# Down weights from split scales, low parts on GpSimd and a stacked low-rank product in a two-layer kernel

## What was changed

The fp16 scales of the down weights are split into two bf16 parts on GpSimd in the index stage, written to DRAM and broadcast from there as `gsh` and `gsl`. GpSimd makes `Wdh` and `Wdl` as two products of integers and a scale part; the rounding on ScalarE and `wtmp` are gone. `inter` lies in two SBUF buffers instead of one PSUM bank, and its low part is made by GpSimd, but for the last step. The low-rank factors are loaded three times, stacked to 96 rows of high and low parts (split on GpSimd), multiplied in fp32r, and VectorE adds the product from PSUM to `Wf`, in steps 3 to 6, with squares in steps 5 to 8. The second token tile's down products of steps 0 to 7 lie in steps 6 to 10. The constant rows of `ks` are filled by a DMA of ScalarE's queue. `wo` is loaded after the last down weight, into room that `gsl` had.

```diff
-    gsc = sb(ctx, "gsc", [P, FM, D], F16)
+    gsh = sb(ctx, "gsh", [P, FM, D], BF16)
...
+    scales_dram = nc.dram_tensor("scales", (2, FM, D), BF16, kind="Internal").ap()
...
-    Wf = sb(l1w, "Wf", [P, KT, D])
+    low_scales = ExitStack()
+    gsl = sb(low_scales, "gsl", [P, FM, D], BF16)
+    low_scales.close()
     wo = sb(l1w, "wo", [P, KT, D])
     bo_b = sb(l1w, "bo_b", [P, D])
+    colnorm = sb(l1w, "colnorm", [P, D])
+    Wf = sb(l1w, "Wf", [P, KT, D])
...
-    wtmp = [sb(ffn, f"wtmp{i}", [P, D]) for i in range(2)]
+    inter = [sb(ffn, f"inter{i}", [P, TOK]) for i in range(2)]
     Wdh = sb(ffn, "Wdh", [P, FM, D], F32R)
+    la_parts, lb_parts = (sb(ffn, f"{name}_parts", [3 * R, D], F32R) for name in ("la", "lb"))
+    kones_r = sb(ffn, "kones_r", [P, 2, S], F32R)
...
-    LATE_STEPS = (6, 7, 8)
+    LATE_DOWNS = {6: (0, 1), 7: (2,), 8: (3, 4), 9: (5,), 10: (6, 7)}
     LORA_STEPS = (2, 3, 4, 5)
-    LORA_ADDS = (3, 5, 7, 9)
-    LORA_SQUARES = (5, 7, 9, LAST)
+    LORA_ADDS = (3, 4, 5, 6)
+    LORA_SQUARES = (5, 6, 7, 8)
     KEY_ONES_STEP = 6
...
-            pe.wait_ge(sem("weight_lo"), m + 1)
+            pe.wait_ge(sem("down_weight"), m + 1)
...
-            pe.wait_ge(sem("BA_out"), KT)
-        for m in late_downs(step):
+            pe.wait_ge(sem("effW"), KT)
+        for m in LATE_DOWNS[step]:
             tensor_down(m, 1)
...
-                pe.wait_ge(sem("lora"), 32)
+                pe.wait_ge(sem("lora_parts"), 4)
             else:
-                pe.wait_ge(sem("BA_out"), k)
-            pe.matmul(PS[:, LORAB, :], la[:, k * P:(k + 1) * P], lb[:], start=True, stop=True).then_inc(sem("BA"), 1)
+                pe.wait_ge(sem("effW"), k)
+            pe.matmul(PS[:, LORAB, :], la_parts[:, k * P:(k + 1) * P], lb_parts[:], start=True, stop=True).then_inc(sem("BA"), 1)
 
         for m in range(FM):
             products(m, 0)
             products(m, 1)
             if m >= DOWN_LAG:
                 tensor_down(m - DOWN_LAG, 0)
-            if m in LATE_STEPS:
+            if m in LATE_DOWNS:
                 tensor_late_downs(m)
...
-        for m in range(2 * len(LATE_STEPS), FM - DOWN_LAG):
-            tensor_down(m, 1)
...
+            act.wait_ge(sem("scale_parts"), 2)
+            act.dma_start(scales_dram.rearrange("b m n -> m b n"), scale_parts[:]).then_inc(sem("scales"), 16)
...
-        def weight_hi(m):
-            act.wait_ge(sem("weight"), m + 1)
-            act.activation(Wdh[:, m, :], wtmp[m % 2][:], ACT.Copy).then_inc(sem("weight_hi"), 1)
...
-            act.activation(inth[:, s, :], inter, ACT.Copy).then_inc(sem("inter_hi"), 1)
+            act.activation(inth[:, s, :], inter[s % 2][:], ACT.Copy).then_inc(sem("inter_hi"), 1)
...
-        def lora_out(k):
-            act.wait_ge(sem("BA"), k + 1)
-            act.activation(sq[:, k, :], PS[:, LORAB, :], ACT.Copy).then_inc(sem("BA_out"), 1)
-
-
         def lora_square(k):
             act.wait_ge(sem("effW"), k + 1)
             act.activation(sq[:, k, :], Wf[:, k, :], ACT.Square).then_inc(sem("effW2"), 1)
 
         def key_ones():
             act.wait_ge(sem("tables2"), 48)
-            act.wait_ge(sem("ks_zero"), 1)
-            act.activation(ks[96:100], kones[96:100].unsqueeze(1).broadcast_to([4, UNIT, 2, S]),
-                           ACT.Copy).then_inc(sem("kones"), 1)
+            act.activation(kones_r[96:100], kones[96:100], ACT.Copy).then_inc(sem("kones"), 1)
+            act.wait_ge(sem("kones"), 1)
+            act.dma_start(ks[96:100].rearrange("p u a n -> p u (a n)").bitcast(F32),
+                          kones_r[96:100].rearrange("p a n -> p (a n)").bitcast(F32).unsqueeze(1)
+                          .broadcast_to([4, UNIT, 2 * S])).then_inc(sem("kones"), 16)
 
         act.wait_ge(sem("unit_scales"), 1)
         for s in range(FM):
             scaled(s, 0)
-            if s in LORA_STEPS:
-                lora_out(LORA_STEPS.index(s))
             if s:
                 inter_hi(s - 1)
             scaled(s, 1)
             silu(s)
             if s == KEY_ONES_STEP:
                 key_ones()
-            weight_hi(s)
             if s in LORA_SQUARES:
                 lora_square(LORA_SQUARES.index(s))
...
-            if s >= 1:
-                dve.wait_ge(sem("inter_lo"), s)
-            dve.tensor_tensor(inter, whole_up, gate[s % 2][:], ALU.mult).then_inc(sem("inter"), 1)
-
-
-        def inter_lo(s):
-            dve.wait_ge(sem("inter_hi"), s + 1)
-            dve.tensor_tensor(intl[:, s, :], inter, inth[:, s, :].bitcast(F32),
+            if s >= 2:
+                dve.wait_ge(sem("inter_lo"), s - 1)
+            dve.tensor_tensor(inter[s % 2][:], whole_up, gate[s % 2][:], ALU.mult).then_inc(sem("inter"), 1)
+
+
+        def last_inter_lo():
+            dve.wait_ge(sem("inter_hi"), FM)
+            dve.wait_ge(sem("inter_lo"), LAST)
+            dve.tensor_tensor(intl[:, LAST, :], inter[LAST % 2][:], inth[:, LAST, :].bitcast(F32),
                               ALU.subtract).then_inc(sem("inter_lo"), 1)
+
+
+        def lora_add(k):
+            dve.wait_ge(sem("BA"), k + 1)
+            if k == 0:
+                dve.wait_ge(sem("lora_W"), 16)
+            dve.tensor_tensor(Wf[:, k, :], Wf[:, k, :], PS[:, LORAB, :], ALU.add).then_inc(sem("effW"), 1)
...
-            if s:
-                inter_lo(s - 1)
             whole_sum(s, 1)
+            if s in LORA_ADDS:
+                lora_add(LORA_ADDS.index(s))
         inter_product(LAST)
-        inter_lo(LAST)
+        last_inter_lo()
...
+        pool.wait_ge(sem("scales16"), 16)
+        scales16, low, high = scale_parts[:, 0].bitcast(F16), scale_parts[:, 0], scale_parts[:, 1]
+        pool.tensor_copy(high, scales16).then_inc(sem("scale_parts"), 1)
+        pool.wait_ge(sem("scale_parts"), 1)
+        pool.tensor_tensor(low, scales16, high, ALU.subtract).then_inc(sem("scale_parts"), 1)
...
-        def weight(m):
+        def down_weight(m):
             if m == 0:
-                pool.wait_ge(sem("gsc"), 16)
-            if m >= 2:
-                pool.wait_ge(sem("weight_lo"), m - 1)
-            pool.tensor_tensor(wtmp[m % 2][:], ints[:, m, 2, :], gsc[:, m, :], ALU.mult).then_inc(sem("weight"), 1)
-
-
-        def weight_lo(m):
-            pool.wait_ge(sem("weight_hi"), m + 1)
-            pool.tensor_tensor(Wdl[:, m, :], wtmp[m % 2][:], Wdh[:, m, :].bitcast(F32), ALU.subtract).then_inc(sem("weight_lo"), 1)
-
-
-        def lora_add(k):
-            pool.wait_ge(sem("BA_out"), k + 1)
-            if k == 0:
-                pool.wait_ge(sem("lora_W"), 16)
-            pool.tensor_tensor(Wf[:, k, :], Wf[:, k, :], sq[:, k, :], ALU.add).then_inc(sem("effW"), 1)
-
-        pool.memset(ones[:], 1.0).then_inc(sem("ones"), 1)
-        weight(0)
-        pool.memset(ks[0:96].bitcast(F32), 0.0).then_inc(sem("ks_zero"), 1)
-        for m in range(FM):
-            if m + 1 < FM:
-                weight(m + 1)
-            weight_lo(m)
-            if m in LORA_ADDS:
-                lora_add(LORA_ADDS.index(m))
+                pool.wait_ge(sem("down_scales"), 32)
+            pool.tensor_tensor(Wdh[:, m, :], ints[:, m, 2, :], gsh[:, m, :], ALU.mult)
+            pool.tensor_tensor(Wdl[:, m, :], ints[:, m, 2, :], gsl[:, m, :], ALU.mult).then_inc(sem("down_weight"), 1)
+
+
+        def lora_split():
+            pool.wait_ge(sem("lora"), 6 * 16)
+            pool.tensor_copy(la_parts[:], la[:]).then_inc(sem("lora_parts"), 1)
+            pool.tensor_copy(lb_parts[:], lb[:]).then_inc(sem("lora_parts"), 1)
+            for done, (whole, parts, low) in enumerate(((la, la_parts, slice(2 * R, 3 * R)), (lb, lb_parts, slice(R, 2 * R)))):
+                pool.wait_ge(sem("lora_parts"), 2 + done)
+                pool.tensor_tensor(parts[low], whole[low], parts[low].bitcast(F32), ALU.subtract).then_inc(sem("lora_parts"), 1)
+            pool.wait_ge(sem("lora_parts"), 4)
+
+
+        def inter_lo(s):
+            pool.wait_ge(sem("inter_hi"), s + 1)
+            pool.tensor_tensor(intl[:, s, :], inter[s % 2][:], inth[:, s, :].bitcast(F32),
+                               ALU.subtract).then_inc(sem("inter_lo"), 1)
+
+        pool.memset(ones[:], 1.0).then_inc(sem("fills"), 1)
+        down_weight(0)
+        lora_split()
+        for m in range(1, FM):
+            down_weight(m)
+            if m == 1:
+                pool.memset(ks[0:96].bitcast(F32), 0.0).then_inc(sem("fills"), 1)
+            inter_lo(m - 1)
...
+        sync.dma_start(scale_parts[:, 0].bitcast(F16), a["gsc"]).then_inc(sem("scales16"), 16)
...
-        sync.dma_start(gsc[:], a["gsc"].partition_broadcast(P)).then_inc(sem("gsc"), 16)
+        sync.wait_ge(sem("scales"), 16)
+        sync.dma_start(gsh[:], scales_dram[1].partition_broadcast(P)).then_inc(sem("down_scales"), 16)
+        sync.wait_ge(sem("diff"), FM)
+        sync.dma_start(gsl[:], scales_dram[0].partition_broadcast(P)).then_inc(sem("down_scales"), 16)
         attention_done(sync)
+        for n in range(3):
```

(53 more changed lines are left out.)

## What the kernel has to compute

```python
def _L0_ffn_ref(x, ...):                       # feed-forward, INTER = 1376
    # dequant_gptq: w[k, n] = q[k, n] * s[g, n] - (z[g, n] + 1) * s[g, n], s in fp16, q of 4 bits
    gate = x2 @ Wg
    up = x2 @ Wu
    inter = gate * jax.nn.sigmoid(gate) * up
    out = (inter @ Wd).astype(jnp.float16)

def _L1_ffn_ref(x, W, lora_A, lora_B, magnitude):
    eff_W = W + lora_B @ lora_A
    column_norm = jnp.sqrt(jnp.sum(eff_W * eff_W, axis=1))
    result = (base + lora) / column_norm[None, None, :]
    return result * magnitude[None, None, :]

x = _layernorm(x + _L0_attn_ref(x, ...))        # 32 heads, top-128 selection of keys
x = _layernorm(x + _L0_ffn_ref(x, ...))
x = _layernorm(x + _L1_attn_ref(x, ...))        # grouped attention, 32 query heads, 8 key heads
x = _layernorm(x + _L1_ffn_ref(x, ...))
```

## The kernel as it stood

| what | value |
|---|---|
| median of 3 runs | 303.51 us (302.73 to 303.55) |
| span of the profiled execution, slowest core | 301.9 us |
| spans of the eight cores | 295.7 to 301.9 us |
| mean granted clock, median of die 0 and die 1 | 0.993 and 0.990 |
| TensorE busy over the span | 270.7 us (90%) |
| VectorE busy | 202.3 us (67%) |
| ScalarE busy | 160.8 us (53%) |
| GpSimd busy | 129.8 us (43%) |
| DMA | 40.82 MB, mean 135 GB/s |

### Its profile

The page is one execution under the profiler, slowest core; times in us unless marked ns, Lnnn a source line. Parts: engine busy times, 40 slices in busy tenths (PEclk is TensorE's granted clock), DMA queues, the critical chain, the costliest instruction groups (busy, mean ns, idle before and its releaser), DMA issues.

```text
span 301.9 us, 4933 instructions; the slowest of 8 cores (295.7 to 301.9 us)
## 1 busy us (share of the span) xinstructions
PE 270.7 (90%) x1666; PEld 205.4 (68%) x1666; DVE 202.3 (67%) x532; ACT 160.8 (53%) x400; POOL 129.8 (43%) x117
## 2 busy tenths in 40 slices
PE   0999999796999999999998988998889989999983
PEld 0998989585696969677665754565667977646462
DVE  0005788989799998999663558775765259933664
ACT  1013457594765657564674347778772206886310
POOL 0001026983736354553242067775773027990001
PEclk9999999798699999999999999999999988999999
DMA  6999959949546929375400019400000790000001
GB/s 167 315 305 356 224 186 313 289 139 320 204 132 211 287 101 299 86 224 179 173 0 2 0 34 335 174 1 2 0 0 2 113 138 14 5 2 2 0 0 69
DMA packets 20504, 40.82 MB, mean 135 GB/s; under 512 B 2106, under 2 KB 9051, under 8 KB 19840
## 3 DMA queue, kind: packets, MB, share of 16 engines
q1 hardware_dynamic: 19716, 39.66, 43.3%
q10 hardware_dynamic: 764, 0.85, 1.7%
HBM read 37.92 MB, written 0.56 MB: 127 GB/s over the span
## 4 chain that ended last, share of the span: by engine, by line
PE 57%; DVE 17%; ACT 9%; issue 6%; POOL 5%; DMA 4%; SPq 1%; DVEq 0%; POOLq 0%; ACTq 0%
PE PS L399 5%; PE PS L528 5%; PE PS L473 4%; PE PS L463 4%; PE PS L558 3%; PE PS L830 3%; PE PS L543 2%; PE PS L413 2%; PE PS L785 2%; PE PS L815 2%; DMA wkw_i<-in_wkw_i 2%; DMA qs<-qlo 2%; DVE gmax L1664 2%; ACT prob L1073 2%; PE PS L576 2%
## 5 line engine op out<-in xcount | busy, mean ns | idle before, releaser
L1817 POOL TENSOR_TENSOR prob<-prob,rsum 128x512 f32<-128x512 f32 (+1 forms) x16 | 25.5, 1596 | 37.6 <-DVE rsum L1506 37.5
L1073 ACT ACTIVATE prob<-prob,nmax 128x128 f32<-128x128 f32 (+1 forms) x64 | 28.3, 444 | 10.7 <-DVE nmax L1499 10.6
L528 PE MATMUL PS<-kT,qT 128*128 128x128 f32 (+1 forms) x128 | 24.7, 336 | 3.7 <-DVE nmax L1499 2.3
L528 PEld LDWEIGHTS PS<-kT,qT 128*128 128x128 f32 x128 | 19.3, 191 | 11.1 <-issue 9.9
L1808 POOL TENSOR_TENSOR qT<-r 64x512 f32<-64x512 f32 x16 | 20.5, 1279 | 14.8 <-DVE r L1487 13.6
L1081 ACT ACTIVATE pT<-PS 128x512 f32<-128x512 f32 (+1 forms) x16 | 13.0, 811 | 22.4 <-PE PS L543 22.3
L678 PE MATMUL PS<-x1h,ints 128*128 128x256 f16 x80 | 19.1, 276 | 5.2 <-DVE gate L1606 2.5
L1664 DVE TENSOR_REDUCE gmax<-PS 128x2 f32<-128x512 f32 x32 | 20.0, 682 | 4.7 <-PE PS L785 4.6
L1773 POOL TENSOR_TENSOR rstd<-stat,minus_half 128x1 f32<-128x1 f32 x8 | 4.4, 552 | 38.4 <-DVE stat L1387 38.4
L1499 DVE CUSTOM_DVE_ANT_0 prob<-PS,mask 128x128 f32<-128x128 f32 (+1 forms) x64 | 19.0, 352 | 1.3 <-PE PS L528 1.0
L1850 POOL TENSOR_TENSOR Wdl<-wtmp,Wdh 128x512 fp32r<-128x512 f32 x11 | 14.1, 1279 | 12.2 <-ACT Wdh L1129 12.2
(11 more groups left out here) (229 smaller groups left out, 783.4 us busy)
## 6 DMA issues: line engine op xcount, KB each, us to landing
wt_o<-in_o_w SPq DMA_DIRECT2D x8, 1024.0 KB, 8.0
zrep<-zeros SPq DMA_DIRECT2D x11, 384.0 KB, 5.6
ints<-in_qpack SPq DMA_DIRECT2D x11, 384.0 KB, 6.7
wq_i<-in_wq_i SPq DMA_DIRECT2D x4, 1024.0 KB, 14.6
wt_qn<-in_qnT SPq DMA_DIRECT2D x8, 512.0 KB, 7.6
wt_pe<-in_q_pe_w SPq DMA_DIRECT2D x8, 256.0 KB, 8.7
gsc<-in_gsc SPq DMA_DIRECT2D x1, 1408.0 KB, 10.2
wt_k<-in_wkT SPq DMA_DIRECT2D x8, 128.0 KB, 8.0
```

The costliest lines, as they stand in the source:

```text
L528: m = pe.matmul(bank[:, h, 0:nk], qT[c % 3][:, h, j * P:(j + 1) * P], keys, start=True, stop=True)
L1073: ins = act.activation(p, p, ACT.Exp, bias=nmax[i % 3][:, h:h + 1], scale=-1.0, accum_out=psum_[i % 3][:, h:h + 1])
L1817: pool.tensor_tensor(p, p, rsum[i % 3][:].unsqueeze(2).broadcast_to([P, HC, nk]), ALU.mult).then_inc(sem("prob"), 1)
```

## Measured

Slower: a run takes 3.6% more time than it did.

The change makes the kernel slower: 313.00 us (312.78 to 315.24) against 303.12 us (302.29 to 303.55) for the kernel before on the same chip, a ratio of 1.036 (95% interval 1.032 to 1.040).

What follows compares the result with a forecast made beforehand. It took the element-wise engines, not TensorE, to bound the feed-forward; shorter steps, after a 2.5 us slip, start step 10 about 2 us earlier, so 303.5 - 2.0 = 301.5 us, 8 times in 10 between 298.8 and 303.8 us.

Steps and rivals of the forecast that it cites:

- a 2 us gain: Whole kernel: step 10 of the feed-forward starts near 216.8 us instead of 218.66 us, and the end moves by the same 2 us.
- the three element-wise engines pace the work, not TensorE: Feed-forward: VectorE, ScalarE and GpSimd set the step, 3.65 us until the low-rank steps begin, then 4.06 us and more.
- the 3.9 us for a step with an addition: Feed-forward after the slip: VectorE and ScalarE together set 3.9 us for a step where an addition or a square joins in.
- two products of 1.15 us and a low part of 0.65 us: GpSimd's work per feed-forward step after the change: 2.9 us, where it had 2.43 us.
- The first low part: Start of the feed-forward: GpSimd reaches it near 190.8 us, after both steps' products, the table split and the 1.81 us fill.
- The named way to a slower kernel: GpSimd's products at 1.3 us or slower, or late table copies: about 305 us; slower by over 0.3% had chance 0.15.
- 3.3 us, and 3.9 us with an addition or a square: Feed-forward steps after the slip at the start: estimated lengths, set by VectorE and ScalarE together.
- most of the 1.9 us key fill: ScalarE's filling of constant rows of `ks`: the change was to take most of its 1.9 us from ScalarE.
- the wait of 0.97 us for ScalarE: Kernel before, feed-forward: VectorE waits 0.97 us for ScalarE's scaled half in each low-rank step.
- the slip at the start: Start of the feed-forward: VectorE's third product needs GpSimd's first low part and slips by about 2.5 us.
- the later load of the output weights: Behind the feed-forward: nothing depends on it, as these weights are first read at about 251 us; no cost.

## Afterwards

### Why the prediction was wrong

**The main cause of the slowdown is a ring of waits, which the forecast of a 2 us gain did not have.** TensorE's low-rank product and VectorE's addition share one PSUM bank, so product k+1 waits until addition k is done. The change put the addition at the end of VectorE's next step, and TensorE's own next step starts only behind the product. With the additions moved one step earlier and nothing else touched, the kernel took 302.79 us, the same as before (ratio 1.000, interval 0.997 to 1.004), instead of 313.00 us. With a ring of the same kind built into the kernel before (ScalarE copies each product out at the end of its next step) and no other part of the change, that kernel took 315.53 us instead of 302.17 us. So the ring is enough for the loss, and without it the loss is gone.

**The step that failed: "the three element-wise engines pace the work, not TensorE".** It held for the kernel before, and I took it for granted in the one after, costing the busy time that each engine gained or lost but not what each newly waits for. The term that this made wrong is the 3.9 us for a step with an addition: the four steps 3 to 6 took 9.2, 6.7, 6.6 and 8.3 us (the first holds 2.4 us in which VectorE waited for GpSimd's first low part, the last TensorE's wait for the fourth addition ahead of its late down products). The diff shows the wait in two lines: the product waits for `effW`, and `LORA_ADDS` are the product's steps plus one. Following it around gives the cost. VectorE ends its step with the addition; only then can TensorE make the product (0.80 us), then the next step's products, then ScalarE two scaled halves, then VectorE its whole step. In the changed kernel that way took 6.68 us, where steps 3 and 4 had taken 4.06 us each. From the start of step 3 to that of step 7 it was 30.7 us instead of 18.4 us, +12.3 us; the steps from 7 to 10 gave back 1.2 us (10.74 us instead of 11.99 us).

The forecast also put at nothing that TensorE's first low-rank product needs the split tables, though its own times give it: the split ends near 186.1 us. TensorE waited 3.1 us for them. That wait is not the cause of the loss, as it was still there in the kernel with the earlier additions, which took 302.79 us.

**The clock made it worse, but is not the cause.** TensorE waited 3.1 us for the split tables, and its granted clock fell to the 1.2 GHz level: products started 0.21 us apart instead of 0.11 us, with a mean of 0.53 from 190 to 198 us. Waits of 1.8 to 2.1 us in each later step kept it going up and down (0.79 in the next two windows of 8 us). With the additions one step earlier the clock fell behind the first wait too (0.60 from 190 to 198 us on the slowest core, then 1.00), and that kernel took no longer than the one before. By the Trainium skill, page "TensorE: Matmul & The Clock Gate", section "What's actually happening", the lower level is the default and activity lifts it; the trace agrees, with the fall behind each wait and the rise behind a stretch of dense products. When throwaway products held the clock at 1.00 through the feed-forward, with the ring kept, that stage became 2.5 us shorter (52.7 us instead of 55.2 us, medians of the cores), but the kernel still took 312.34 us (ratio 1.029, interval 1.024 to 1.035, to the kernel before). Behind the stage its slowest core waited 2.4 us for a DMA, the clock fell to 0.61 for 8 us, and that part took 82.1 us instead of 78.0 us; why was not tried.

**GpSimd's sums were right where they were made.** The forecast was two products of 1.15 us and a low part of 0.65 us; measured were 1.15, 1.16 and 0.73 us. The first low part was forecast for about 190.8 us and ended at 190.8 us. The named way to a slower kernel, products at 1.3 us or slower or late tables, did not happen, though the slower kernel did. A low part took 0.73 us there against 0.41 us for the same shape on VectorE before. The Trainium skill, page "GPSIMD Engine Reference", section "3.1 Elementwise — side-by-side cycle accounting", has a factor of 1.96 between the two engines for an fp32 addition at 2048 columns; these two traces, at 256 columns, show 1.8. But the two low parts differ in more than the engine, as VectorE had read one input from PSUM: the one low part that the change left on VectorE, with both inputs in SBUF and GpSimd at work beside it, took 0.78 us, longer than GpSimd's.

**Without the ring the step lengths were right, but for one step.** The forecast was 3.3 us, and 3.9 us with an addition or a square. With product and addition k in the same step (no ring), the products one step later (no wait for the split tables) and GpSimd's first low parts put ahead of the split of the low-rank factors and of its 1.8 us fill of `ks`, most steps took 3.4 to 4.0 us (3.37 without an addition, 3.97 with one), and the kernel 299.39 us (ratio 0.991 to the kernel before, interval 0.988 to 0.994). Step 6 took 5.33 us there, after 5.72 us before. The forecast took most of the 1.9 us key fill from ScalarE; but ScalarE kept a copy of 0.63 us and then 0.82 us for issuing the DMA that replaced the fill, and VectorE waited 1.28 us for it. A reading was off too: the wait of 0.97 us for ScalarE, given for each low-rank step, stands in three of the four (0.56 us in the first).

**What was mis-sized even without the ring: the slip at the start.** The forecast let VectorE's third product slip by 2.5 us and kept 2 us of gain. With the ring and TensorE's wait for the split tables gone but GpSimd's order kept, VectorE waited 3.1 us for the first low part, TensorE 4.3 us, and the clock fell to 0.57 from 190 to 198 us; that kernel took 303.15 us, no gain (ratio 1.001, interval 0.998 to 1.003). Putting the low parts first is what turned it into a gain of about 0.9%. How much of the slip is the wait and how much the clock behind it was not taken apart.

**Nothing behind the stage hurt, as forecast.** From the last low part to the end the slowest core took 78.0 us, before 78.6 us; the later load of the output weights cost nothing.

### What to carry to other kernels

When work moves to another engine, follow each semaphore around once: if A waits for something that B does at the end of its step, and B's step needs A's work of that step, the two run one after the other, however idle both look. A single PSUM bank between producer and reader makes such a ring easily; the addition one step earlier broke it at no cost here. The Trainium skill, page "Perfetto Trace Analysis", section "Matmuls", advises rotating independent matmul groups through several PSUM banks; here the low-rank product had only one bank, and a second one was not tried. In the profile of this case the sign was that TensorE, VectorE and ScalarE went less busy in the same slices, with the same wait once per step.

### What the runs showed of the hardware that was not expected

On the slowest core of the changed kernel the granted clock fell again behind waits of TensorE of 1.8 to 2.1 us, one in each step of about 6.6 us: the mean was 0.79 from 198 to 214 us. Holding the clock up in that stage with throwaway products did not clearly bring time back: on five of the eight cores of the kernel with filled waits the part behind the feed-forward took 80.2 to 82.1 us, where all eight cores of the changed kernel took 78.0 to 78.6 us.

GpSimd's subtraction took as long on 32 partitions (1.26 us for 32x512) as on 128 (1.28 us for 128x512 in the kernel before), so splitting the low-rank factors cost two whole operations for a quarter of the data each.

VectorE's subtraction of 128x256 elements took 0.41 us where it read one input from PSUM, and 0.76 to 0.79 us on all eight cores of each changed kernel, where it read both from SBUF while GpSimd made additions of 128x512. Which of the two it was is not shown, but on all eight cores VectorE's next addition, `X` plus `y` of 128x512, took 0.85 to 0.87 us in the kernel before, where GpSimd was still at work, and 0.69 us in the changed kernel, where it had stopped.
